# Relative attention: rows mixed per head, with the value and output weights folded into one matrix

**Trace summary.** The page is one execution under the profiler, slowest core; times in us unless marked ns, Lnnn a source line. Parts: engine busy times, 40 slices in busy tenths (PEclk is TensorE's granted clock), DMA queues, the critical chain, the costliest instruction groups (busy, mean ns, idle before and its releaser), DMA issues. The chain is left out here.

```text
span 2222.3 us, 33888 instructions; the slowest of 8 cores (2206.6 to 2222.3 us)
## 1 busy us (share of the span) xinstructions
PE 1941.3 (87%) x12162; PEld 1208.0 (54%) x12162; DVE 1523.1 (69%) x3184; ACT 1024.0 (46%) x1537; POOL 800.6 (36%) x985
## 2 busy tenths in 40 slices
PE   5899879999999999996839999999879999547878
PEld 5788732233323333333629888888767777412256
DVE  5787788999999999991835444454457776546543
ACT  3344536787777777775712222122132221116720
POOL 4357874333221121200443334234354452155310
PEclk9999978999999999998959999999969999758989
DMA  4024642222211211103640201100030000343110
GB/s 128 1 63 114 185 136 82 84 61 82 74 40 53 62 36 57 38 23 112 207 144 1 91 22 31 35 22 29 13 102 24 20 14 12 91 125 106 52 40 10
DMA packets 117965, 145.73 MB, mean 66 GB/s; under 512 B 23720, under 2 KB 92584, under 8 KB 117162
## 3 DMA queue, kind: packets, MB, share of 16 engines
q1 hardware_dynamic: 93558, 105.99, 15.7%
q0 software_dynamic: 23168, 36.53, 5.6%
q10 hardware_dynamic: 1076, 1.06, 0.2%
HBM read 94.15 MB, written 49.03 MB: 64 GB/s over the span
## 5 line engine op out<-in xcount | busy, mean ns | idle before, releaser
L1378 ACT ACTIVATE f_fa_probs<-f_fa_score 128x1024 f32<-128x1024 f32 x576 | 562.1, 1023 | 208.2 <-PE f_fa_score L1526 205.5
L1423 DVE TENSOR_REDUCE f_ready_pm<-f_fa_ring 128x1 f32<-128x512 f32 x980 | 611.2, 683 | 22.7 <-PE f_fa_ring L1499 18.3
L1541 PE MATMUL f_fa_acc<-f_fa_probs,f_fa_va 128*32 128x512 f32 (+1 forms) x2112 | 256.2, 557 | 2.2 <-ACT f_fa_probs L1378 1.1
L1526 PE MATMUL f_fa_score<-f_fa_qs,f_fa_ks 64*128 64x512 bf16 (+1 forms) x1408 | 196.7, 382 | 17.2 <-issue 10.5
L1499 PE MATMUL f_fa_ring<-f_fa_ks,f_fa_qs 64*128 64x512 bf16 x704 | 178.6, 397 | 28.5 <-DMA f_fa_qs<-ffn_qk 17.6
L1499 PEld LDWEIGHTS f_fa_ring<-f_fa_ks,f_fa_qs 64*128 64x128 bf16 x704 | 50.7, 93 | 218.8 <-DVE f_ready_pm L1423 127.8
L1280 POOL CAST f_fa_pair<-f_fa_mx 128x16 bf16<-128x16 f32 (+1 forms) x38 | 7.4, 194 | 375.8 <-DVE f_fa_mx L1431 375.8
L2117 POOL TENSOR_TENSOR fe_hl<-fe_v,fe_hh 128x384 fp32r<-128x384 f32 x88 | 88.9, 1017 | 101.9 <-ACT fe_hh L2172 101.7
L1526 PE MATMUL f_fa_score<-f_ready_qs,f_ready_ks 64*128 64x512 bf16 (+1 forms) x896 | 123.6, 387 | 0.3 <-ACT f_fa_probs L1378 0.2
L2215 DVE SCALAR_TENSOR_TENSOR fe_acc<-fe_ex,fe_row,fe_acc 128x256 f32<-128x256 f32 x132 | 63.9, 484 | 84.1 <-PE fe_ex L2304 81.1
L1526 PEld LDWEIGHTS f_fa_score<-f_fa_qs,f_fa_ks 64*128 64x128 bf16 (+1 forms) x1408 | 69.9, 95 | 79.6 <-issue 23.7
(11 more groups left out here) (483 smaller groups left out, 4742.1 us busy)
## 6 DMA issues: line engine op xcount, KB each, us to landing
ffn_qk<-fr_parts SPq DMA_DIRECT2D x96, 128.0 KB, 2.7
f_fa_raw<-w POOLq DMA_DIRECT2D x20, 512.0 KB, 4.1
fe_row<-sorted_rows SPq DMA_DIRECT2D x10, 780.0 KB, 4.3
f_fa_ks<-ffn_qk SPq DMA_DIRECT2D x52, 128.0 KB
f_fa_qs<-ffn_qk SPq DMA_DIRECT2D x72, 64.0 KB
fr_x<-x SPq DMA_DIRECT2D x8, 512.0 KB, 7.1
after_linear<-fr_x SPq DMA_DIRECT2D x8, 512.0 KB, 4.1
ffn_src<-fr_src SPq DMA_DIRECT2D x8, 512.0 KB, 4.4
```

Of the source, the lines that this page charges most:

```text
L1378: nc.scalar.activation(probs[n % 4][:, :, :], score[n % 2][:, :, :], ACT.Exp, scale=SCALE).then_inc(exp_done, 1)
L1423: nc.vector.tensor_reduce(pm[:, j % 2, j // 4, j // 2 % 2:j // 2 % 2 + 1], bank(x)[:, :], AX.X, ALU.max).then_inc(ring_read, 1)
L1526: mm = nc.tensor.matmul(score[n % 2][:, h], ks[u % NB][rows, part, k * P:(k + 1) * P], qs[u % NB][rows, part, queries], start=part == 0, s ...
L1541: mm = nc.tensor.matmul(acc[32 * s:32 * s + 32, :], va[u % NB][:, k, h, :], probs[n % 4][:, h, at:at + HQ], start=k == 0, stop=k == KT - 1)
```

**Starting point.**

- median of 3 runs: 2225.59 us (2224.07 to 2232.48)
- profiled execution, its own time: 2224.22 us
- profiled span, slowest core (5): 2222.3 us (cores 2206.6 to 2222.3)
- busy over the span: PE 87%, DVE 69%, ACT 46%, POOL 36%
- relative attention, from its first projection to its last store's issue: 1632.6 to 1908.2 us
- busy in 1778 to 1805 (27 us): PE 25.88, DVE 19.72, POOL 15.16, ACT 8.25 us

**Reference program.**

```python
h = (x - mu) * jax.lax.rsqrt(var + 1e-05) * gamma + beta
q = (h @ Wq).reshape(I, B, H, F)
k = (h @ Wq).reshape(I, B, H, F)
v = (h @ Wv).reshape(I, B, H, F)
r = (pe @ Wr).reshape(I, H, F)
content = jnp.einsum('ibnf,jbnf->ijbn', q + u_bias, k)
pos = jnp.einsum('ibnf,jnf->ijbn', q + v_bias, r)
pos = _left_shift(pos)
attn = jax.nn.softmax((content + pos) / sqrt_d, axis=1)
o = jnp.einsum('ijbn,jbnf->ibnf', attn, v).reshape(I, B, H * F)
return o @ Wout + bout
```

**Modification.** The value projection is gone. The output is linear in the rows, so the 4 normalized rows `h` (256 channels) are mixed per head with that head's probabilities, and the result `g` (8 heads x 256 channels) is multiplied with Wv_n Wout_n, a 256 x 256 matrix for each head. These 8 products are made on the chip in round 0 by 16 matmuls of 256 columns in plain fp32 (`fold`), and split. Of each tile ScalarE copies the rows of items 1 to 3 to PSUM (`take_rows`) and makes the first term of each head (`first_rows`, 8 activations of 256 elements), VectorE adds the other 3 (24 instructions of 256 elements in place of 32 of 128). The mixed rows are twice as wide: 16 transposes, two high and two low splits, and 48 output matmuls of 256 columns instead of 24. A tile's heads go in two halves, and the second half is mixed before the low part of tile j+1's rows is made. The normalized rows have 3 buffers instead of 1, their transposes 2 instead of 3.

```diff
+            def take_rows(j):
+                act.wait_ge(h_ready, 2 * (j + 1))
...
+                nc.scalar.copy(h_ps[:, 0:(B - 1) * C], flat(h[:, j % NH, 1:B])).then_inc(h_taken, 1)
+            def first_rows(j, half):
+                act.wait_ge(soft_chain, (j + 1) * SOFT)
+                if j:
+                    act.wait_ge(o_turned, 2 * j - 1 + half)
+                for n in range(4 * half, 4 * half + 4):
+                    nc.scalar.activation(g[:, n], h[:, j % NH, 0], ACT.Copy, scale=sc[:, 0, n:n + 1]).then_inc(first_mixed, 1)
+            def folded_high(i):
+                act.wait_ge(fold_made, i + 1)
+                nc.scalar.copy(flat(wvo_hi[:, 4 * i:4 * i + 4]), h_ps[:, :]).then_inc(fold_hi, 1)
...
+            def mix(j, half):
+                dve.wait_ge(first_mixed, j * H + 4 * (half + 1))
+                dve.wait_ge(h_taken, j + 1)
+                for k in range(1, B):
+                    if k > 1:
+                        dve.wait_ge(mixed, j * 3 * H + half * 12 + (k - 1) * 4)
+                    for n in range(4 * half, 4 * half + 4):
+                        nc.vector.scalar_tensor_tensor(out=g[:, n], in0=h_ps[:, (k - 1) * C:k * C], scalar=sc[:, k, n:n + 1], in1=g[:, n],
+                                                       op0=ALU.mult, op1=ALU.add).then_inc(mixed, 1)
...
-            def value(j, b):
-                if j or b:
-                    pe.wait_ge(mixed, (j * B + b) * H)
-                project(j, b, v_ps, wv_hi, wv_lo, v_made)
+            def fold(i):
+                if i:
+                    pe.wait_ge(fold_lo, i)
...
+                for x in range(4):
+                    n, c = divmod(4 * i + x, CH)
+                    mm = nc.tensor.matmul(h_ps[:, x * C:(x + 1) * C], wvt[:, n, c * P:(c + 1) * P], wout[:, n, :], start=True, stop=True)
+                mm.then_inc(fold_made, 1)
...
             def output(j):
-                pe.wait_ge(oT_lo_ready, j + 1)
+                pe.wait_ge(oT_lo_ready, 2 * (j + 1))
...
-                for n in range(H):
-                    mm = three(out_ps, (oT_hi[:, n], oT_lo[:, n]), (wo_hi[:, n], wo_lo[:, n]), n == 0, n == H - 1)
+                for m in range(GC):
+                    mm = three(out_ps, (oT_hi[:, m], oT_lo[:, m]), (wvo_hi[:, m], wvo_lo[:, m]), m == 0, m == GC - 1)
```

VectorE's order of work in a round, cut to the lines that moved:

```diff
@@ vector step
-                value = value_of(j, b)
-                if value:
-                    mix(*value)
                 if b == 0:
                     if known(j - 1):
                         dot(j - 1, 3)
...
+                    if known(j - 2):
+                        turned_result_low(j - 2, 1)
                 elif known(j):
                     dot(j, b - 1)
                 if b == 1:
...
-                    if known(j - 2):
-                        turned_result_low(j - 2)
+                    if known(j - 1):
+                        mix(j - 1, 0)
                     if measured_item(j) is not None:
                         measure_rows(measured_item(j))
...
+                if b == 2 and known(j - 1):
+                    mix(j - 1, 1)
                 if turned_tile(j, b) is not None:
                     turned_low(turned_tile(j, b))
...
+                if b == 3 and known(j - 1):
+                    turned_result_low(j - 1, 0)
+                if j == 0:
+                    folded_low(b)
```

More of the change, by code:

```diff
@@ L2853, in relative_attention @@
     FW = H * FE
-    E, NT = 9, 3
+    E, NT, NH = 9, 2, 3
+    GC = CH * H
     SCALE = 1.0 / C ** 0.5
@@ L2862, in relative_attention @@
         nmean, shift, nhalf = sb("nmean", [P, K4]), sb("shift", [P, K4]), sb("nhalf", [P, K4])
[L2863 removed]
+        h1, h = sb("h1", [P, B, C]), sb("h", [P, NH, B, C])
         ident, gamma, beta, bout = ready["ident"], ready["gamma"], ready["beta"], ready["bout"]
         wq_hi, wq_lo = sb("wq_hi", [P, CH, FW], F32R), sb("wq_lo", [P, CH, FW], F32R)
[L2866 to L2868 removed]
+        wvo_hi, wvo_lo = sb("wvo_hi", [P, GC, C], F32R), sb("wvo_lo", [P, GC, C], F32R)
+        oT_hi, oT_lo = sb("oT_hi", [P, GC, P], F32R), sb("oT_lo", [P, GC, P], F32R)
         wr, wqt = ready["wr"], sb("wqt", [P, H, C])
@@ L2876, in relative_attention @@
         hT_hi, hT_lo = sb("hT_hi", [P, NT, CH, G], F32R), sb("hT_lo", [P, NT, CH, G], F32R)
-        q, o = sb("q", [P, 2, B, FW]), sb("o", [P, FW])
+        q = sb("q", [P, 2, B, FW])
+        raw = [ready["raw0"][:, :]] + [q[:, 1, 2 * n:2 * n + 2].rearrange("p b f -> p (b f)") for n in range(2)]
+        g = wr[:, :, :].rearrange("p c f -> p (c f)").rearrange("p (h c) -> p h c", h=H)
         prod = [sb(f"prod{i}", [P, FW]) for i in range(B)]
@@ L2881, in relative_attention @@
         mx = sb("mx", [P, H])
-        oT_hi, oT_lo = sb("oT_hi", [P, H, P], F32R), sb("oT_lo", [P, H, P], F32R)
         tp = ps("tp", [P, 1024])
-        v_ps, q_ps = ps("values", [P, FW]), ps("queries", [P, FW])
+        h_ps, q_ps = ps("rows", [P, B * C]), ps("queries", [P, FW])
         posT_ps, last_ps = ps("terms", [P, G]), ps("last", [P, G])
@@ L2896, in relative_attention @@
         h_ready, turned, hT_hi_ready, hT_lo_ready = sem("h_ready"), sem("turned"), sem("hT_hi_ready"), sem("hT_lo_ready")
-        q_made, q_ready, v_made, mixed = sem("q_made"), sem("q_ready"), sem("v_made"), sem("mixed")
+        q_made, q_ready, first_mixed, mixed = sem("q_made"), sem("q_ready"), sem("first_mixed"), sem("mixed")
+        h_taken, fold_made, fold_hi, fold_lo = sem("h_taken"), sem("fold_made"), sem("fold_hi"), sem("fold_lo")
         posT_made, posT_ready, pos_made = sem("posT_made"), sem("posT_ready"), sem("pos_made")
@@ L2923, in turned_tile @@
             return j + 1 if b == 2 and 0 <= j < NJ - 1 else 0 if (j, b) == (-2, 3) else None
-        def value_of(j, b):
-            n = j * B + b - B - 1
-            return divmod(n, B) if 0 <= n < NJ * B else None
         def flat(a):
             return a.rearrange("p a b -> p (a b)")
-        raws = [(w["b_wq"], wq_hi, wq_lo), (w["b_wv"], wv_hi, wv_lo), (w["b_wout"], wo_hi, wo_lo)]
+        raws = [w["b_wq"], w["b_wvt"], w["b_wout"]]
+        wvt, wout = (a.rearrange("p (h c) -> p h c", h=H) for a in raw[1:])
         @block.sync
@@ L2945, in load_raw @@
             def load_raw(n):
[L2946 to L2948 removed]
+                sp.dma_start(raw[n], flat(raws[n])).then_inc(raw_in[n - 1], 16)
             load(0)
@@ L2952, in _ @@
             load_raw(1)
+            load_raw(2)
             load(1)
-            load_raw(2)
             load(2)
@@ L2997, in scale @@
                 pool.wait_ge(normalized, (j + 1) * K4)
-                pool.wait_ge(turned, j)
+                if j >= NH:
+                    pool.wait_ge(turned, j - NH + 1)
+                    pool.wait_ge(h_taken, j - NH + 1)
+                    pool.wait_ge(first_mixed, (j - NH + 1) * H)
                 for n, (par, op) in enumerate(((gamma, ALU.mult), (beta, ALU.add))):
-                    nc.gpsimd.tensor_tensor(h[:, :, :], h1[:, :, :] if n == 0 else h[:, :, :],
+                    nc.gpsimd.tensor_tensor(h[:, j % NH], h1[:, :, :] if n == 0 else h[:, j % NH],
                                             par[:, :].rearrange("p (o c) -> p o c", o=1).broadcast_to([P, B, C]),
@@ L3024, in _, with high @@
         def _(act):
[L3025 to L3028, removed]
+            def high():
+                nc.scalar.copy(flat(wq_hi[:, :, :]), raw[0]).then_inc(split_hi, 1)
+            def take_rows(j):
+                act.wait_ge(h_ready, 2 * (j + 1))
+                if j:
+                    act.wait_ge(mixed, j * 3 * H)
+                else:
+                    act.wait_ge(fold_lo, B)
+                nc.scalar.copy(h_ps[:, 0:(B - 1) * C], flat(h[:, j % NH, 1:B])).then_inc(h_taken, 1)
+            def first_rows(j, half):
+                act.wait_ge(soft_chain, (j + 1) * SOFT)
+                if j:
+                    act.wait_ge(o_turned, 2 * j - 1 + half)
[4 more added lines that the diff above has]
+                nc.scalar.copy(flat(wvo_hi[:, 4 * i:4 * i + 4]), h_ps[:, :]).then_inc(fold_hi, 1)
             def turned_in(j):
@@ L3033, in turned_in @@
                 if j >= NT:
-                    act.wait_ge(v_made, (j - NT + 1) * B)
+                    act.wait_ge(q_made, (j - NT + 1) * B)
                     act.wait_ge(posT_made, j - NT + 1)
@@ L3062, in exponentials, with turned_result @@
                 nc.scalar.activation(sc[:, :, :], sc[:, :, :], ACT.Exp, scale=SCALE).then_inc(exp_ready, 1)
-            def turned_result(j):
-                act.wait_ge(o_turned, j + 1)
+            def turned_result(j, half):
+                act.wait_ge(o_turned, 2 * j + half + 1)
                 if j:
                     act.wait_ge(out_made, j)
-                nc.scalar.copy(flat(oT_hi[:, :, :]), tp[:, :]).then_inc(oT_hi_ready, 1)
+                nc.scalar.copy(flat(oT_hi[:, half * H:(half + 1) * H]), tp[:, :]).then_inc(oT_hi_ready, 1)
             def step(j, b, known):
+                if b == 0 and j == -3:
```

(100 more changed lines are left out.)

15 lines of the change are left out of this document (1 added, 14 removed).

**Predicted.** The prediction took TensorE to bound the stage before the change and VectorE after it. Tiles save 17.5 us, the tail 2, and the folding costs 8: 11.5 us less, rounded up a little, giving 2213 us, range 2199 to 2229.

**After the run.** New time over old: 0.9948, so faster.

| | before | after |
|---|---|---|
| median, 5 executions each | 2226.24 us (2224.07 to 2232.48) | 2216.57 us (2213.89 to 2219.70) |
| ratio | | 0.9948, 95% interval 0.9930 to 0.9965 |
| profiled execution, slowest core | 2222.3 us | 2217.7 us (core 1) |

A forecast was written before the change was run, and what follows sets the result against it.

The forecast's parts named there:

- less work on TensorE: Per tile, TensorE loses 48 matmuls (11.2 us), gains 24 and 8 transposes (3.9 us), and needs about 22 us.
- TensorE sets the pace before the change: In the stage that changes, TensorE was taken as the bound, busy 25.18 and 25.88 of 27 us.
- A tile of 27.5 us: Between first and last exponentials: VectorE's 26 us plus waits for exponentials and transposed first half; seven tiles save 17.5 us.
- The mixing: VectorE's mixing in a tile: six runs of four wider instructions, 1.75 us each, 10.5 us together, 1.9 more.
- The lead-in, 8 us more: Round 0: folding's 16 fp32 matmuls and four splits come, splits like Wv's go; 8 us more, 4 to 13 possible.
- The tail, 2 us less: After the last exponentials: value projections and mixing leave, a serial second half and doubled output come; about 2 us less.
- The rival: In the tiles, ScalarE, query-buffer and transpose-bank waits in series with VectorE: 31 us a tile, about 2238 us; slower 0.10.

**Why the prediction was right, and where it was off.**

The kernel was forecast at 2213 us, 0.6% faster, and took 2216.57 us, 0.5% faster. The direction held, and so did its reason, less work on TensorE. The time of a tile did not, and the sum came near because errors offset, which was in part luck.

**The main cause.** The change made the kernel faster because it takes the value projection off TensorE, 48 matmuls of 512 columns a tile against 24 of 256 and 8 transposes added. With 30 such matmuls put back and nothing else changed, the stage took 277.2 us, against 265.3 us in the changed kernel and 275.9 us before (medians of 8 cores, one profiled execution each). Between the exponentials of the first tile and of the last, 7 tiles, it was 206.1 us, against 197.9 and 209.3: 8.2 of the 11.4 us that the change had gained there. What made the other 3.1 us is open. Most of the rest came in the lead-in (43.2 us, against 39.9), where the kernel before had only one value projection, so that part is no measure of the change. The three middle tiles did not get slower (30.4 us against 30.3): TensorE idled 4.6 us less and ran at the full clock. The last tile shows the cause most plainly. VectorE's wait for the turned result was 4.0 us there, 6.3 with the matmuls put back, and 1.5 with half of the output product left out; the tile took 24.6, 29.3 and 22.1 us.

**TensorE sets the pace before the change: only partly.** It was busy for 25 to 26 of 27 us. But with GpSimd's scaling moved out of the way of the softmax the kernel before got faster too, 0.9968 (0.9950 to 0.9986), and its 7 tiles from first to last exponentials took 201.6 instead of 209.3 us. TensorE waited for VectorE's first mixing (1.82 us in a middle tile), and that waited for the softmax.

**A tile of 27.5 us, from 26 us of VectorE's work and 1.5 us of waits: the step that failed.** Measured were 28.3 us on average, 197.9 us for 7 tiles, so the tiles gave 11.4 us and not 17.5. The mixing was sized right (12 instructions in 5.04 us, two such runs, where 10.5 us were forecast). What was missing lies in the middle tiles, 30.3 us each. In one of 30.7 us VectorE was busy for 26.7 us, 0.7 over the forecast, and not busy for 4.0 us, where 1.5 us had been put for the waits.

The wait for the transposed first half was 2.3 us of that. The loop goes on from the softmax over ScalarE's first heads and its copy to TensorE, which idles 4.7 or 5.7 us, works on at 1.2 GHz, and returns the transposed result late.

The busy time hides a wait of its own. Beside GpSimd's scaling of a later tile, additions of 0.19 us took 0.77, 2.44 and 1.41 us in one tile, each until a GpSimd instruction ended. This was so before the change too (1.44 and 1.93 us in a middle tile), and the forecast counted it as VectorE's work; the softmax of a middle tile took 4.9 or 5.6 us before and 5.7 or 6.7 after, so about 1 us of it is new. With the scaling moved behind the softmax, a middle tile took 27.4 us and 7 tiles 187.6, and the kernel 0.9892 of the one before (0.9848 to 0.9935). So the held softmax is in the loop in the middle tiles. TensorE's stretch is in it in the last tile, as above. In the middle tiles the lines of the changed kernel lead through it, but the run with half of the output product left out (7 tiles in 184.2 us) does not show it apart, as its softmax was mostly not held either.

To shorten TensorE's idle time alone gave nothing: with ScalarE's copy of the query ahead of its first heads the kernel took 0.9944 of the one before, and with the copy ahead of the exponentials it was slower, 1.0068.

**The lead-in, 8 us more: mis-sized.** From the first projection to the first exponentials it was 5.8 us more (34.1 to 39.9). The folding took 9.5 us on TensorE, 3.8 of them for the first quarter at the lower clock. The other 3.7 us fell into waits or were given back by the splits of the value and output weights, which went; how much by each was not measured. Four products of 256 columns took 1.9 us, 0.47 us each, which is four times the 0.118 us of an fp32r matmul of that width. The Trainium skill ("FP8 and Floating Point Precision", "TensorE Precision Notes") states four passes for true fp32, and the trace agrees.

**The tail, 2 us less: mis-sized.** It was 3.6 us less (32.0 to 28.4). Which of its terms was off was not measured.

The errors offset in part: 6.1 us too much for the tiles, 2.2 too much for the lead-in, 1.6 too little for the tail.

**The rival,** waits in series until a tile takes 31 us, was real in the middle tiles (30.3 us) and absent at the ends (26.4 and 24.6 us), which kept the sum on the faster side.

**What to carry to other kernels.**

When work is taken off the engine that sets the pace, look for the loop of waits that comes next, and not only for the busiest engine. Here VectorE was busy for 26.7 of 30.7 us. The rest was waits, 2.3 us of it for TensorE's transposes, and a hold by GpSimd stood within the busy time. Before adding up VectorE's instructions, compare the long rows of a small operation with its short ones: where 32-element additions take 0.2 us in one tile and 2.4 in another, look at what GpSimd runs at that moment, and move that first. Such a hold stands in a profile as busy time, so a sum of busy times takes it for work; here it could be read in the trace before the change. An engine that is relieved may also lose its clock, so a part of the work removed comes back as slower work: TensorE's granted clock in a middle tile fell from 1.00 to 0.89, some 2.6 us a tile.

**What the runs showed of the hardware.**

- The hold between VectorE and GpSimd lengthened not only the softmax. When the softmax came clear of it, the final addition of the bias (two SBUF inputs, 0.42 us alone) took 1.89 us, and the softmax's last addition 1.36 us instead of 0.19.
- With 7.0 us a tile of needless matmuls TensorE's granted clock was 1.00 in the middle of the stage, and 0.89 without them; the middle tiles took 30.4 and 30.3 us.
- Mixing from PSUM kept its pace of 12 instructions in 5.04 us beside a GpSimd product; in the last tile, with GpSimd idle, 24 took 10.01 us.
